# Moving the first FFN's low-rank pieces ahead of the weight splits on ScalarE, and the reciprocal root between two dequantisings on GpSimd

## The chip, the cores and the metric

The kernel runs on all 8 cores of one Trainium2 chip, each on its own two of the 16 batch entries; no core waits for another. The metric is the device time in microseconds of the slowest core, so a change counts only as far as it moves the core that ends last. TensorE is called PE here, VectorE DVE, ScalarE ACT, GpSimd POOL and SyncE SP, as in the profile.

## The reference, cut to what matters

Each core has an input x of 128 rows (2 batch entries x 64 channels) by 512. Four residual layers follow each other:

```
x = x + tanh(g_xattn[0]) * attention0(layernorm(x), ctx)        # softmax(q k) v
x = x + tanh(g_ffn[0])   * ffn0(layernorm(x))                   # x @ kernel + bias + low-rank
x = x + tanh(g_xattn[1]) * attention1(layernorm(x), ctx, ctx)   # 8 heads
x = x + tanh(g_ffn[1])   * ffn1(layernorm(x))                   # x @ (int8 weights * scales)^T + bias
```

The low-rank term of ffn0 is `B_mixed (A_mixed x) + B_shared (A_shared x)`, with the mixed pair chosen from 16 by a gate. The weights of ffn1 are 512 x 512 int8 numbers with one scale for each 64 of them. A layernorm divides by the root of the variance over the 512 columns.

## The kernel before, in words

One core holds its 128 x 512 activations whole. The rows are the partitions; the 512 columns are cut into four chunks of 128 (`k`), and some results into two halves. Everything is written out by hand: five instruction streams, one for each engine, in a fixed order, joined by semaphores. Nothing is planned or reordered at run time, so an instruction that waits holds all that stand behind it in its own stream. SP issues all loads at the start, in the order in which they are needed; the last is `q_scale` (L272, 1 MB), the scales of ffn1 spread out to the size of the weights.

**The first FFN.** The layernorm is never applied to the input of the matmul. The kernel multiplies the raw transposed activations `x1t` with the weights (`under_kernel(h, k)`, L528: half `h` of the outputs, chunk `k` of the contraction) and corrects afterwards: the mean enters as one more row of a low-rank product (`under_lora(h)`, L531), and the reciprocal root of the variance as a scale on the result (`rstd_g`, L756). `x1t` is written by eight additions of DVE (L711); the last four follow the second reciprocal (L707), when the second batch entry's attention is ready. For that low-rank product PE computes

- the column sums of A, `a_sum` (L522, four matmuls with a vector of ones), which ACT copies out of PSUM (L342);
- the column sums of the dense weights (L526) and of the low-rank product (L548), into four single-row pieces of PSUM, which ACT copies, negated, into the last row of `b_stack` (L360, "the row pieces");
- `z = A^T x1` with the mean as its 65th row (L542), which ACT copies out as `zt` (L356).

PE's order around the change: `a_sum` (L522), dense column sums (L526), `under_kernel(0, 0)`, four transpositions for the row statistics (L539), `z` (L542), low-rank column sums (L548), `under_kernel(0, 1..3)`, `under_kernel(1, 0)`, `under_lora(0)`, `under_kernel(1, 1..3)`, `under_lora(1)`. DVE forms mean and variance from the transposed-back activations (L741 to L672), POOL the reciprocal root (`inverse_root(1)`, L849), DVE scales it (L747), dequantises two weight chunks, and only then adds the FFN's result (L756), takes the statistics of the sum (L759 to L672) and, after `inverse_root(2)` on POOL, scales the next query weights (`wq_s`, L763), with which the second attention begins.

**The weights of the second FFN** are prepared in the same stretch. Four chunks `w1[k]` are dequantised, chunks 1 and 2 by POOL (L902), 0 and 3 by DVE (L737). Each is then split into a high part (ACT, `weight_high`, L351) and a low part (POOL, `weight_low`, L896: it needs that chunk's high part), in the order 1, 2, 0, 3 (`W_ORDER`). POOL's stream is

```python
            dequantise(1)
            dequantise(2)
            weight_low(0)
            inverse_root(1)
            weight_low(1)
            weight_low(2)
            weight_low(3)
            inverse_root(2)
```

and ACT's is: `a_sum` out, `bias_g` (L346), high part of chunk 1, high part of chunk 2, `zt`, row pieces, high parts of chunks 0 and 3, then the second attention's work.

Of the kernel before, what the change touches and what calls it, by code (L numbers as in the profile page):

```python
# [63 lines left out]
def flamingo_pair(nc, a, out):  # L64
    with ExitStack() as ctx:
        def sb(name, shape, dt=F32):
            return ctx.enter_context(nc.sbuf_tensor(name, shape, dt))

        def sem(name):
            return ctx.enter_context(nc.semaphore(name))  # L70
# [76 lines left out]
        rec = sb("rec", [P, PB, KC])  # L147
        bv0_g = sb("bv0_g", [P, P])
        xbt = sb("xbt", [P, KC, P])
        x1t = sb("x1t", [P, KC, P])  # L150

        gate_select = sb("gate_select", [P, LORA_PARTS, R])
        a_rows = sb("a_rows", [LROWS, T // 2])
        a_sum = sb("a_sum", [LROWS, 1])
        kern_half = sb("kern_half", [P, 2, T])
        kern_sum = sb("kern_sum", [P, T])
        zt = sb("zt", [LROWS + 1, P])
        y0 = sb("y0", [P, T])  # L160
        x2 = sb("x2", [P, T])
        x2b = sb("x2b", [P, T])
# [52 lines left out]
        num_ready, rec_done, xbt_done, x1t_done = sem("num_ready"), sem("rec_done"), sem("xbt_done"), sem("x1t_done")  # L215
        select_done, mix_ready, a_rows_done, b_done = sem("select_done"), sem("mix_ready"), sem("a_rows_done"), sem("b_done")
        a_ready, a_done, u0_done = sem("a_ready"), sem("a_done"), sem("u0_done")
        a_sum_ready, a_sum_done, kern_added = sem("a_sum_ready"), sem("a_sum_done"), sem("kern_added")
        u0_ready, z_ready, z_done = sem("u0_ready"), sem("z_ready"), sem("z_done")
        x1_ready, y0_done = sem("x1_ready"), sem("y0_done")  # L220
        f0_ready, x2_done, x2b_done = sem("f0_ready"), sem("x2_done"), sem("x2b_done")
# [57 lines left out]
        def _(act):  # L279
# [58 lines left out]
            for k in (1, 2):  # L338
                A(q_f32[:, k - 1, :], q8[:, k, :], ACT.Copy).then_inc(q_f32_done, 1)  # L339

            act.wait_ge(a_sum_ready, 1)
            A(a_sum[:], bank[5][0:LROWS, 0:1], ACT.Copy).then_inc(a_sum_done, 1)  # L342

            act.wait_ge(rows_in, 16)
            for i, g in enumerate((GF0, GF1)):
                A(bias_g[:, i, :], bias_rows[:, i, :], ACT.Copy, scale=tg[:, g:g + 1]).then_inc(bias_done, 1)  # L346
# [3 lines left out]
                act.wait_ge(*w1_made[k])  # L350
                A(w1_hi[:, k, :], w1[:, k, :], ACT.Copy).then_inc(w1_hi_done, 1)  # L351

            weight_high(W_ORDER[0])
            weight_high(W_ORDER[1])
            act.wait_ge(z_ready, 1)
            A(zt[:], bank[2][0:LROWS + 1, 0:P], ACT.Copy).then_inc(z_done, 1)  # L356

            act.wait_ge(u0_ready, 1)
            for k in range(KC):
                A(b_stack[LROWS:LROWS + 1, cols(k)], bank[6][R * k:R * k + 1, 0:P], ACT.Copy, scale=-1.0).then_inc(u0_done, 1)  # L360

            weight_high(W_ORDER[2])
            weight_high(W_ORDER[3])

            act.wait_ge(mv_done[2], 1)
            for h in range(2):
# [29 lines left out]
        def _(pe):  # L396
# [119 lines left out]
            weighted_values(1, 2, 5)  # L516
            weighted_values(1, 3, 6).then_inc(num_ready, 1)

            pe.wait_ge(share_a_in, 16)
            pe.wait_ge(a_done, 1)  # L520
            for k in range(KC):
                last = mm(bank[5][0:LROWS, 0:1], a_t[:, k, 0:LROWS], ones[:, 0:1], start=(k == 0), stop=(k == KC - 1))  # L522
            last.then_inc(a_sum_ready, 1)
            pe.wait_ge(kern_added, 3)
            for k in range(KC):
                mm(bank[6][R * k:R * k + 1, 0:P], ones[:, 0:1], kern_sum[:, cols(k)], start=True, stop=False)  # L526
# [10 lines left out]
            for k in range(KC):  # L537
                pe.wait_ge(x1t_done, KC + k + 1)
                last = turn(bank[4][:, cols(k)], x1t[:, k, :], ident)  # L539
            last.then_inc(x1_ready, 1)  # L540
            for k in range(KC):
                last = mm(bank[2][0:LROWS + 1, 0:P], a_t[:, k, :], x1t[:, k, :], start=(k == 0), stop=(k == KC - 1))  # L542
            last.then_inc(z_ready, 1)
            pe.wait_ge(a_sum_done, 1)
            pe.wait_ge(b_done, 2)
            pe.wait_ge(share_b_in, 16)
            for k in range(KC):
                last = mm(bank[6][R * k:R * k + 1, 0:P], a_sum[:], b_stack[0:LROWS, cols(k)], start=False, stop=True)  # L548
            last.then_inc(u0_ready, 1)
            for k in range(1, KC):  # L550
                under_kernel(0, k)
            under_kernel(1, 0)
            pe.wait_ge(z_done, 1)
            pe.wait_ge(u0_done, KC)
            under_lora(0)
            for k in range(1, KC):
# [286 lines left out]
        @block.gpsimd  # L843
        def _(pool):
            g = nc.gpsimd

            def inverse_root(i):
                pool.wait_ge(eps_done[i], 1)
                g.tensor_tensor(rstd[i][:], var_eps[i][:], neg_half[:], ALU.pow).then_inc(rstd_done[i], 1)  # L849

            g.memset(pack_a[C:P, :], 0.0).then_inc(pack_a_zero, 1)
            pool.wait_ge(pack_a_zero, 1)
            g.memset(neg_half[:], -0.5)
            g.memset(a_t[:, :, LROWS:LROWS + 1], 1.0 / T)
            g.memset(ones[:], 1.0)
            g.memset(ones_r[:].bitcast(F32), 1.0)
            g.memset(v0[:, :, :, C:V1C], 1.0).then_inc(ones_done, 1)
            pool.wait_ge(ones_done, 1)

            g.memset(qa[C:QROWS].bitcast(F32), 0.0).then_inc(qa_zero, 1)  # L860
            pool.wait_ge(qa_zero, 1)


            pool.wait_ge(ca_done, 1)
            g.tensor_tensor(cb[0:C, 0, :], ctx1[0:C, :], ca[0:C, 0, :].bitcast(F32), ALU.subtract).then_inc(cb_lo_done, 1)

            def query_low(b):
                pool.wait_ge(q_full_done, b + 1)
                pool.wait_ge(qa_done, b + 2)
                g.tensor_tensor(qb[C:P, b, :], q_full[:, b, :], qa[0:C, b, :].bitcast(F32), ALU.subtract).then_inc(qb_lo_done, 1)  # L870

            pool.wait_ge(cb_lo_done, 1)
            inverse_root(0)
            pool.wait_ge(rstd_done[0], 1)
            query_low(0)
            pool.wait_ge(qb_lo_done, 1)
            pool.wait_ge(cb_hi1_done, 1)
            g.tensor_tensor(cb[0:C, 1, :], ctx1[C:P, :], cb[C:P, 1, :].bitcast(F32), ALU.subtract).then_inc(cb_lo_done, 1)
            pool.wait_ge(cb_lo_done, 2)
            query_low(1)  # L880
            pool.wait_ge(qb_lo_done, 2)

            pool.wait_ge(xt_inn, 16)
            pool.wait_ge(bv0_done, 1)
            g.tensor_tensor(xbt[:], xt_in[:], bv0_g[:].unsqueeze(1).broadcast_to([P, KC, P]), ALU.add).then_inc(xbt_done, 1)  # L885

            pool.wait_ge(kern_in, 16)
            for i in range(2):
                g.tensor_tensor(kern_half[:, i, :], kern[:, 2 * i, :], kern[:, 2 * i + 1, :], ALU.add).then_inc(kern_added, 1)  # L889
            pool.wait_ge(kern_added, 2)  # L890
            g.tensor_tensor(kern_sum[:], kern_half[:, 0, :], kern_half[:, 1, :], ALU.add).then_inc(kern_added, 1)

            def weight_low(n):
                k = W_ORDER[n]
                pool.wait_ge(w1_hi_done, n + 1)
                g.tensor_tensor(w1_lo[:, k, :], w1[:, k, :], w1_hi[:, k, :].bitcast(F32), ALU.subtract).then_inc(w1_lo_done, 1)  # L896

            def dequantise(k):

                pool.wait_ge(q_f32_done, k)  # L900
                pool.wait_ge(scale_in, 16)
                g.tensor_tensor(w1[:, k, :], q_f32[:, k - 1, :], q_scale[:, k, :], ALU.mult).then_inc(w1_pool_done, 1)  # L902

            dequantise(1)
            dequantise(2)
            weight_low(0)
            inverse_root(1)
            weight_low(1)
            weight_low(2)
            weight_low(3)  # L910
            inverse_root(2)
            pool.wait_ge(bias_done, 2)
            for h in range(2):
                pool.wait_ge(x3_done, h + 1)
                g.tensor_tensor(y3[:, HALF[h]], x3[:, HALF[h]], bias_g[:, 1, HALF[h]], ALU.add).then_inc(y3_done, 1)  # L915
            inverse_root(3)
# [68 lines left out]
```

## Time and profile before

| | us |
|---|---|
| median of 3 runs | 53.7 (53.69 to 55.49) |
| the profiled execution | 53.91 |
| its span, slowest core (5) | 52.0 |
| its span, fastest cores (0 and 4) | 50.1 |
| busy on core 5: PE / DVE / ACT / POOL | 45.5 / 28.3 / 24.5 / 23.0 |

The span runs from the first to the last instruction on a core; 1.91 us of the profiled execution's time lie around it. Busy time says how long an engine had an instruction in work. Times in a timeline count from the start of that core's span. In timeline rows and in the chain the first number is the start, the second the length; a row with "x4" merges four instructions, and back-to-back instructions overlap by up to 0.1 us, so the starts tell the pace.

### The profile page before, as it was taken

To read this page: it belongs to the slowest core of one execution; us is meant where nothing else is said; L and a number is where in the kernel's file an instruction comes from. 1 tells how busy PE (TensorE), PEld (TensorE's weight loads), DVE (VectorE), ACT (ScalarE), POOL (GpSimd) and SP (SyncE) were. 2 spreads that over 40 slices of the span, in tenths; PEclk is the share of its full clock that TensorE was granted. 3 is DMA by queue.
4 is the path that set the end of the run, shared out by engine and by line. 5 is a ranking of instruction groups with operands and counts; after the bars stand their busy time and mean duration, and the time that the engine had idled before them with its cause. 6 is when DMAs were issued, how large, how long until landed. Compare 5 with 4: busy or idle time off the path is not lost.

```text
span 52.0 us, 996 instructions; the slowest of 8 cores (50.1 to 52.0 us)
## 1 busy us (share of the span) xinstructions
PE 45.5 (88%) x378; PEld 33.4 (64%) x378; DVE 28.3 (54%) x70; ACT 24.5 (47%) x54; POOL 23.0 (44%) x31
## 2 busy tenths in 40 slices
PE   4997996999999999999999954999799989999700
PEld 2334354397798986699976914893378579689500
DVE  2403999999020008442748407996447580799730
ACT  1907399857970762044091594363365935140000
POOL 5801809995036009990009999279500000482000
PEclk9999999999999999999999999999999999999999
DMA  0299899999999899995100000000000000000032
GB/s 0 50 320 196 272 306 148 239 384 257 249 317 315 258 314 367 319 372 249 63 13 0 0 0 0 0 6 0 13 0 0 0 6 0 13 0 0 0 103 98
DMA packets 2965, 6.82 MB, mean 131 GB/s; under 512 B 816, under 2 KB 1392, under 8 KB 2704
## 3 DMA queue, kind: packets, MB, share of 16 engines
q1 hardware_dynamic: 2672, 6.36, 41.2%
q10 hardware_dynamic: 288, 0.39, 2.4%
q8 instruction: 3, 0.05, 0.4%
q14 instruction: 2, 0.02, 0.1%
HBM read 6.49 MB, written 0.26 MB: 130 GB/s over the span
## 4 chain that ended last, share of the span: by engine, by line
DMA 31%; SPq 19%; PE 15%; POOL 14%; DVE 9%; ACT 4%; issue 3%; POOLq 0%; DVEq 0%
DMA q_scale<-in_q_scale 31%; POOL w_lo L896 7%; POOL w L902 5%; PE banks L643 5%; SPq L264 4%; PE banks L612 3%; DVE w L737 3%; SPq L271 3%; PE banks L620 3%; ACT prob L378 2%; PE banks L580 2%; POOL rstd L849 2%; DVE x L840 2%; SPq L268 2%; SPq L266 1%
## 5 line engine op out<-in xcount | busy, mean ns | idle before, releaser
L461 PEld LDWEIGHTS banks<-v,prob 128*128 128x128 f32 x64 | 7.7, 191 | 0.7 <-issue 0.4
L461 PE MATMUL banks<-v,prob 128*128 128x65 f32 x64 | 7.9, 274 | 0.0
L406 PE MATMUL banks<-const-bfloat16-1.0 128*128 128x512 bf16 (+1 forms) x16 | 5.9, 481 | 0.8 <-PEq L981 0.8
L896 POOL TENSOR_TENSOR w_lo<-w,w_hi 128x512 fp32r<-128x512 f32 x4 | 5.0, 1265 | 1.3 <-ACT w_hi L351 1.3
L324 ACT ACTIVATE prob<-banks 128x512 f32<-128x512 f32 (+1 forms) x6 | 4.2, 739 | 2.8 <-PE banks L446 2.7
L915 POOL TENSOR_TENSOR y<-x,bias_g 128x256 f32<-128x256 f32 x2 | 1.4, 729 | 7.8 <-DVE x L808 7.8
L689 DVE TENSOR_REDUCE neg_max<-banks 128x2 f32<-128x1024 f32 x4 | 4.6, 1213 | 0.0
L902 POOL TENSOR_TENSOR w<-q_f,q_scale 128x512 f32<-128x512 f32 x2 | 2.5, 1266 | 4.0 <-DMA q_scale<-in_q_scale 4.0
L406 PEld LDWEIGHTS banks<-const-bfloat16-1.0 128*128 128x128 bf16 x16 | 1.8, 124 | 3.6 <-issue 3.6
L529 PE MATMUL banks<-kern,x1t 128*128 128x256 f32 x16 | 4.2, 392 | 0.0
L351 ACT ACTIVATE w_hi<-w 128x512 fp32r<-128x512 f32 x4 | 2.5, 632 | 3.3 <-POOL w L902 1.7
L889 POOL TENSOR_TENSOR kern_half<-kern 128x512 f32<-128x512 f32 x2 | 2.5, 1273 | 3.0 <-DMA kern<-in_kern 3.0
L445 PE MATMUL banks<-qa,ca 128*128 128x512 f32 x8 | 3.4, 429 | 0.0
L529 PEld LDWEIGHTS banks<-kern,x1t 128*128 128x128 f32 x16 | 2.9, 189 | 0.8 <-issue 0.4
L707 DVE RECIPROCAL rec<-banks 128x4 f32<-128x4 f32 x2 | 0.4, 184 | 5.2 <-PE banks L461 5.2
L446 PE MATMUL banks<-qb,cb 128*128 128x512 f32 x8 | 3.2, 394 | 0.0
L849 POOL TENSOR_TENSOR rstd<-var_eps,neg_half 128x1 f32<-128x1 f32 x4 | 2.2, 554 | 1.8 <-ACT qa L302 1.6
L431 PE MATMUL banks<-ca,qa 128*128 128x512 f32 x8 | 2.4, 422 | 0.4 <-ACT q_full L298 0.4
L870 POOL TENSOR_TENSOR qb<-q_full,qa 64x512 fp32r<-64x512 f32 x2 | 2.6, 1284 | 0.2
L339 ACT ACTIVATE q_f<-q_words 128x512 f32<-128x512 int8 x2 | 1.1, 622 | 3.1 <-DMA q_words<-in_q_words 3.1
L885 POOL TENSOR_TENSOR xbt<-xt_in,bv_g 128x512 f32<-128x512 f32 x1 | 1.3, 1276 | 2.8 <-DMA xt_in<-in_xt 2.8
L532 PE MATMUL banks<-b_stack,zt 65*128 65x256 f32 x4 | 1.3, 398 | 1.4 <-ACT b_stack L360 1.4
(135 smaller groups left out, 97.7 us busy)
## 6 DMA issues: line engine op xcount, KB each, us to landing
lora_ab<-in_lora_ab SPq DMA_DIRECT2D x4, 512.0 KB, 8.3
kern<-in_kern SPq DMA_DIRECT2D x1, 1024.0 KB, 13.8
q_scale<-in_q_scale SPq DMA_DIRECT2D x1, 1024.0 KB, 16.2
bias_rows<-in_bias_rows SPq DMA_DIRECT2D x1, 512.0 KB, 15.0
pack_c<-in_pack_c SPq DMA_DIRECT2D x1, 321.0 KB, 15.1
ctx<-in_ctx ACTq DMA_DIRECT2D x1, 256.0 KB, 3.4
x_in<-in_x SPq DMA_DIRECT2D x1, 256.0 KB, 3.7
xt_in<-in_xt SPq DMA_DIRECT2D x1, 256.0 KB, 10.1
```

The costliest lines, as they stand in the source:

```text
L324: A(prob[:, b, 2 * g + j.start:2 * g + j.stop, :], pair(b, g)[:, j, :], ACT.Exp).then_inc(exp_done, 1)
L406: mm(bank[b][:, 0:width], idle_stationary, idle_moving[:, 0:width], start=True, stop=True)
L445: mm(pair(b, g)[:, j, :], ca[:, b, cols(c)], qa[:, b, :], start=True, stop=False)
L446: last = mm(pair(b, g)[:, j, :], cb[:, b, cols(c)], qb[:, b, :], start=False, stop=True)
L461: last = mm(bank[b][:, k * V1C:k * V1C + V1C], prob[:, b, c, cols(k)], v0[:, c, b, :], start=(c == 0 and k == 0), stop=(c == KC - 1 and k ...
L529: return mm(f0_part[h], x1t[:, k, :], kern[:, k, FFN_PART[h]], start=(k == 0), stop=False)
L643: done = mm(f1_part[h], moved[:, k, :], part[:, k, FFN_PART[h]], start=(first and k == 0), stop=(last and k == KC - 1))
L689: v.tensor_reduce(neg_max[:, b, 2 * g:2 * g + 2], pair(b, g)[:], AX.X, ALU.max, negate=True).then_inc(max_done, 1)
L849: g.tensor_tensor(rstd[i][:], var_eps[i][:], neg_half[:], ALU.pow).then_inc(rstd_done[i], 1)
L870: g.tensor_tensor(qb[C:P, b, :], q_full[:, b, :], qa[0:C, b, :].bitcast(F32), ALU.subtract).then_inc(qb_lo_done, 1)
L896: g.tensor_tensor(w1_lo[:, k, :], w1[:, k, :], w1_hi[:, k, :].bitcast(F32), ALU.subtract).then_inc(w1_lo_done, 1)
L902: g.tensor_tensor(w1[:, k, :], q_f32[:, k - 1, :], q_scale[:, k, :], ALU.mult).then_inc(w1_pool_done, 1)
```

## The change

Five edits, all around the first FFN:

1. The matmuls for `a_sum` (L522) and its copy (L342) go. `x1t` gets a 129th column of ones in each chunk (one more GpSimd memset at the start), so that the `z` matmuls give the column sums of A as a 129th column; `zt` becomes 129 wide, and the low-rank column sums (L548) take that column.
2. PE's waits on the shared A and on `a_done` move from ahead of L522 to ahead of `z`.
3. `under_kernel(0, 1)` moves ahead of the low-rank column sums, which now wait for `zt`.
4. On ACT, `zt` and the row pieces stand ahead of all four high parts.
5. On POOL, `inverse_root(1)` stands between `dequantise(1)` and `dequantise(2)`; it stood after `weight_low(0)`.

```diff
-        x1t = sb("x1t", [P, KC, P])
+        x1t_one = sb("x1t", [P, KC, P + 1])
+        x1t = x1t_one[:, :, 0:P]
...
-        zt = sb("zt", [LROWS + 1, P])
+        zt = sb("zt", [LROWS + 1, P + 1])
@@ ScalarE
-            act.wait_ge(a_sum_ready, 1)
-            A(a_sum[:], bank[5][0:LROWS, 0:1], ACT.Copy).then_inc(a_sum_done, 1)
...
-            weight_high(W_ORDER[0])
-            weight_high(W_ORDER[1])
             act.wait_ge(z_ready, 1)
-            A(zt[:], bank[2][0:LROWS + 1, 0:P], ACT.Copy).then_inc(z_done, 1)
+            A(zt[:], bank[2][0:LROWS + 1, 0:P + 1], ACT.Copy).then_inc(z_done, 1)
             act.wait_ge(u0_ready, 1)
             for k in range(KC):
                 A(b_stack[LROWS:LROWS + 1, cols(k)], ...).then_inc(u0_done, 1)
-            weight_high(W_ORDER[2])
-            weight_high(W_ORDER[3])
+            for k in W_ORDER:
+                weight_high(k)
@@ TensorE
-            pe.wait_ge(share_a_in, 16)
-            pe.wait_ge(a_done, 1)
-            for k in range(KC):
-                last = mm(bank[5][0:LROWS, 0:1], a_t[:, k, 0:LROWS], ones[:, 0:1], ...)
-            last.then_inc(a_sum_ready, 1)
...
+            pe.wait_ge(share_a_in, 16)
+            pe.wait_ge(a_done, 1)
             for k in range(KC):
-                last = mm(bank[2][0:LROWS + 1, 0:P], a_t[:, k, :], x1t[:, k, :], ...)
+                last = mm(bank[2][0:LROWS + 1, 0:P + 1], a_t[:, k, :], x1t_one[:, k, :], ...)
             last.then_inc(z_ready, 1)
-            pe.wait_ge(a_sum_done, 1)
+            under_kernel(0, 1)
+            pe.wait_ge(z_done, 1)
             pe.wait_ge(b_done, 2)
             pe.wait_ge(share_b_in, 16)
             for k in range(KC):
-                last = mm(bank[6][R * k:R * k + 1, 0:P], a_sum[:], b_stack[0:LROWS, cols(k)], ...)
+                last = mm(bank[6][R * k:R * k + 1, 0:P], zt[0:LROWS, P:P + 1], b_stack[0:LROWS, cols(k)], ...)
             last.then_inc(u0_ready, 1)
-            for k in range(1, KC):
+            for k in range(2, KC):
                 under_kernel(0, k)
             under_kernel(1, 0)
-            pe.wait_ge(z_done, 1)
             pe.wait_ge(u0_done, KC)
             under_lora(0)
@@ GpSimd
+            g.memset(x1t_one[:, :, P:P + 1], 1.0)
...
             dequantise(1)
+            inverse_root(1)
             dequantise(2)
             weight_low(0)
-            inverse_root(1)
             weight_low(1)
```

## Rows read from the trace of the kernel before

**Rows 1.** The cores' spans, with the mean granted TensorE clock.
```profile
core 0: 50.1 us, clock 1.000
core 5: 52.0 us, clock 1.000
core 7: 51.6 us, clock 1.000
```

**Rows 2.** The chain of waits of core 5: start, length, what.
```profile
11.03 16.16 DMA q_scale<-in_q_scale
...
33.38 0.64 ACT w_hi L351
...
37.12 0.30 DVE wq_s L763
```

**Rows 3.** Timeline of core 5, GpSimd.
```profile
1.08 0.11 POOL L854 MEMSET a_t<- 128x4 f32 x1
...
4.99 1.26 POOL L865 TENSOR_TENSOR cb<-ctx,ca 64x512 fp32r<-64x512 f32 x1 [2.47 <-ACT ca L287]
...
27.33 2.49 POOL L902 TENSOR_TENSOR w<-q_f,q_scale 128x512 f32<-128x512 f32 x2 [3.96 <-DMA q_scale<-in_q_scale]
29.78 1.27 POOL L896 TENSOR_TENSOR w_lo<-w,w_hi 128x512 fp32r<-128x512 f32 x1
31.00 0.56 POOL L849 TENSOR_TENSOR rstd<-var_eps,neg_half 128x1 f32<-128x1 f32 x1
31.53 1.27 POOL L896 TENSOR_TENSOR w_lo<-w,w_hi 128x512 fp32r<-128x512 f32 x1
34.09 2.50 POOL L896 TENSOR_TENSOR w_lo<-w,w_hi 128x512 fp32r<-128x512 f32 x2 [1.29 <-ACT w_hi L351]
36.55 0.54 POOL L849 TENSOR_TENSOR rstd<-var_eps,neg_half 128x1 f32<-128x1 f32 x1
```

**Rows 4.** Timelines of core 0, GpSimd and VectorE.
```profile
25.00 2.50 POOL L902 TENSOR_TENSOR w<-q_f,q_scale 128x512 f32<-128x512 f32 x2 [2.58 <-DMA q_scale<-in_q_scale]
...
35.21 0.29 DVE L763 TENSOR_SCALAR wq_s<-pack_c,rstd 128x128 f32<-128x128 f32 x1 [1.04 <-POOL rstd L849]
```

**Rows 5.** Timelines of core 7, GpSimd and VectorE.
```profile
26.92 2.50 POOL L902 TENSOR_TENSOR w<-q_f,q_scale 128x512 f32<-128x512 f32 x2 [4.16 <-DMA q_scale<-in_q_scale]
...
25.79 0.18 DVE L707 RECIPROCAL rec<-banks 128x4 f32<-128x4 f32 x1 [0.95 <-PE banks L461]
...
28.69 0.15 DVE L672 TENSOR_SCALAR var_eps<-mean_var 128x1 f32<-128x1 f32 x1
...
36.73 0.28 DVE L763 TENSOR_SCALAR wq_s<-pack_c,rstd 128x128 f32<-128x128 f32 x1 [1.05 <-POOL rstd L849]
```

**Rows 6.** Timeline of core 5, TensorE's matmuls.
```profile
25.43 0.63 PE L522 MATMUL banks<-ones,a_t 128*64 128x1 f32 x8
...
26.31 0.70 PE L529 MATMUL banks<-kern,x1t 128*128 128x256 f32 x2
...
27.29 1.04 PE L542 MATMUL banks<-x1t,a_t 128*65 128x128 f32 x8
28.25 0.40 PE L548 MATMUL banks<-b_stack,a_sum 64*1 64x128 f32 x8
28.58 1.99 PE L529 MATMUL banks<-kern,x1t 128*128 128x256 f32 x8
31.95 0.67 PE L532 MATMUL banks<-b_stack,zt 65*128 65x256 f32 x2 [1.38 <-ACT b_stack L360]
```

**Rows 7.** Timelines of core 5, VectorE and ScalarE.
```profile
25.53 0.18 DVE L707 RECIPROCAL rec<-banks 128x4 f32<-128x4 f32 x1 [0.27 <-PE banks L461]
25.75 0.86 DVE L711 SCALAR_TENSOR_TENSOR x1t<-banks,rec,xbt 128x64 f32<-128x64 f32 x4
...
34.72 0.47 DVE L756 SCALAR_TENSOR_TENSOR x<-banks,rstd_g,y 128x256 f32<-128x256 f32 x1
...
35.93 0.15 DVE L672 TENSOR_SCALAR var_eps<-mean_var 128x1 f32<-128x1 f32 x1
...
30.67 1.14 ACT L360 ACTIVATE b_stack<-banks 1x128 f32<-1x128 f32 x4
```

**Rows 8.** The instructions of L737 on core 5: shortest, median, longest in ns.
```profile
L737 DVE TENSOR_TENSOR w<-q_words,q_scale x2: 678/1146/1614, 31.7 to 33.3; 128x512 f32<-128x512 int8 x2
```

More of the change, by code:

```diff
@@ L149, in flamingo_pair @@
         xbt = sb("xbt", [P, KC, P])
-        x1t = sb("x1t", [P, KC, P])
+        x1t_one = sb("x1t", [P, KC, P + 1])
+        x1t = x1t_one[:, :, 0:P]
         gate_select = sb("gate_select", [P, LORA_PARTS, R])
         a_rows = sb("a_rows", [LROWS, T // 2])
-        a_sum = sb("a_sum", [LROWS, 1])
         kern_half = sb("kern_half", [P, 2, T])
         kern_sum = sb("kern_sum", [P, T])
-        zt = sb("zt", [LROWS + 1, P])
+        zt = sb("zt", [LROWS + 1, P + 1])
         y0 = sb("y0", [P, T])
@@ L217, in flamingo_pair @@
         a_ready, a_done, u0_done = sem("a_ready"), sem("a_done"), sem("u0_done")
-        a_sum_ready, a_sum_done, kern_added = sem("a_sum_ready"), sem("a_sum_done"), sem("kern_added")
+        kern_added = sem("kern_added")
         u0_ready, z_ready, z_done = sem("u0_ready"), sem("z_ready"), sem("z_done")
@@ L517, in _ @@
             weighted_values(1, 3, 6).then_inc(num_ready, 1)
-            pe.wait_ge(share_a_in, 16)
-            pe.wait_ge(a_done, 1)
-            for k in range(KC):
-                last = mm(bank[5][0:LROWS, 0:1], a_t[:, k, 0:LROWS], ones[:, 0:1], start=(k == 0), stop=(k == KC - 1))
-            last.then_inc(a_sum_ready, 1)
             pe.wait_ge(kern_added, 3)
@@ L531, in under_lora @@
             def under_lora(h):
-                mm(f0_part[h], zt[:], b_stack[:, FFN_PART[h]], start=False, stop=True).then_inc(f0_ready, 1)
+                mm(f0_part[h], zt[:, 0:P], b_stack[:, FFN_PART[h]], start=False, stop=True).then_inc(f0_ready, 1)
             pe.wait_ge(kern_in, 16)
@@ L540, in _ @@
             last.then_inc(x1_ready, 1)
+            pe.wait_ge(share_a_in, 16)
+            pe.wait_ge(a_done, 1)
             for k in range(KC):
-                last = mm(bank[2][0:LROWS + 1, 0:P], a_t[:, k, :], x1t[:, k, :], start=(k == 0), stop=(k == KC - 1))
+                last = mm(bank[2][0:LROWS + 1, 0:P + 1], a_t[:, k, :], x1t_one[:, k, :], start=(k == 0), stop=(k == KC - 1))
             last.then_inc(z_ready, 1)
-            pe.wait_ge(a_sum_done, 1)
+            under_kernel(0, 1)
+            pe.wait_ge(z_done, 1)
             pe.wait_ge(b_done, 2)
@@ L547, in _ @@
             for k in range(KC):
-                last = mm(bank[6][R * k:R * k + 1, 0:P], a_sum[:], b_stack[0:LROWS, cols(k)], start=False, stop=True)
+                last = mm(bank[6][R * k:R * k + 1, 0:P], zt[0:LROWS, P:P + 1], b_stack[0:LROWS, cols(k)], start=False, stop=True)
             last.then_inc(u0_ready, 1)
-            for k in range(1, KC):
+            for k in range(2, KC):
                 under_kernel(0, k)
             under_kernel(1, 0)
-            pe.wait_ge(z_done, 1)
             pe.wait_ge(u0_done, KC)
```

## The prediction

> **What bounds the kernel now.** I read the spans of the cores first, then the chain of waits of the slowest, then the timelines of three cores around the first FFN.
>
> The spans [rows 1] differ by 1.9 us, so one core, 5, sets the metric. Its chain [rows 2] says by what: `q_scale` lands at 27.2. Its GpSimd timeline [rows 3] goes on from there: two dequantisings, a low part, the root at 31.00, a low part, an idle 1.29 for a high part (ACT makes it at 33.38, behind DVE's L737), two low parts, root 2, and `wq_s` at 37.12. From there to the end every core takes the same: 52.0 - 37.12 = 14.88 on core 5, 51.6 - 36.73 = 14.87 on core 7, 50.1 - 35.21 = 14.89 on core 0 [rows 1, 2, 4, 5]. So **the start of `wq_s` on the worst core decides**, and nothing behind it is touched by the change.
>
> Two things run towards that start. One is the landing of `q_scale`, q, read as the start of L902: `wq_s` starts at q + 9.79 on core 5 [rows 2, 3] and q + 9.81 on core 7 [rows 5]. The other is the end of the first attention, read as the second reciprocal's start, r: 25.53 on core 5 [rows 7], 25.79 on core 7 [rows 5], the latest of the eight. Core 0 has q = 25.00 [rows 4]; 9.8 behind it would be 34.8, but `wq_s` starts at 35.21: there r already limits.
>
> **The change, step by step, on core 5.**
>
> *The sums of A.* Without L522 PE is free at 25.43 for the dense sums [rows 6], but `under_kernel(0, 0)` needs the first piece of `x1t`: 25.75 + 0.28 (the length of one of four additions that overlap to span 0.86 [rows 7]) and 0.09, my estimate, to get to PE: 26.12 instead of 26.31. `z` starts 0.98 behind it as before [rows 6], at 27.10, and ends at 28.14. The 129th column is 1/128 of 1.04, 0.01. The moved waits are met already: L522 ran behind them at 25.43. The added memset is 128x4; such a one takes 0.11, inside POOL's 2.47 of waiting before L865 [rows 3]; without that cover it would cost the 0.11. ACT's dropped copy of `a_sum` lay in idle time.
>
> *Row pieces.* `zt` copies from 28.17 to 28.42. PE does `under_kernel(0, 1)` meanwhile: `z` start + 0.96 is 28.06, and a quarter of 1.99 brings 28.55 [rows 6], so the new wait on `zt` costs nothing, by a margin of 0.1. The low-rank sums end 0.40 later, at 28.95; the pieces run from 28.98 to 30.12 (1.14 [rows 7]). PE has three `under_kernel` to do until 30.35, so its stall of 1.38 at L532 [rows 6] goes. That alone is worth nothing: before, DVE took the FFN's result only after L737.
>
> *What is queued behind.* All four high parts now stand behind the pieces. The first starts at 30.06, takes 0.63 (0.64 in the chain [rows 2]) and lets POOL begin its first low part 0.07 behind, at 30.76, which is r + 5.23 whatever q is. Before, it began at 29.78 [rows 3]. This is the price of the edit: the low parts are now tied to r.
>
> *The root.* POOL's first dequantising ends at 28.58; the variance is there (core 7's at 28.69 + 0.15 [rows 5], core 5's 0.26 earlier, as its r). Root 28.58 to 29.11, second dequantising to 30.36. DVE's L737 can start at 29.31 (0.73 behind the root's start, as 31.73 to 31.00) instead of 31.73. What is late next is POOL: four low parts at a pace of 1.23 (34.09 to 36.55 for two [rows 3]) are 4.92, and from root 2 to `wq_s` it is 0.57. Without interference: 30.76 + 4.92 + 0.57 = 36.25, or r + 10.72. On core 7, now the worst, 36.51. The FFN's own path is covered: `under_lora(1)` ends by 30.35 + 2 x 0.67 + 3 x 0.50 = 33.2, and from the start of the second half's sum to its variance it is 1.36 (34.72 to 36.08 [rows 7]), which makes 34.6, some 1.1 us before POOL needs it.
>
> *Interference of L737 and POOL.* This is the unknown. The two equal L737 took 1614 and 678 ns [rows 8]. The long one began at 31.73, while POOL's L896 ran until 32.80 [rows 3], and ended 0.54 after it. So DVE waits out a whole POOL instruction. No row shows POOL waiting for DVE: behind that L896 POOL had nothing to do. The bounds: POOL loses nothing, or the whole of each L737, 2 x 0.68 = 1.36. I take it that the use is exclusive both ways, since the nearest row shows an instruction waited out, not shared. Then on core 7: root from 28.65 (variance), second dequantising 29.18 to 30.43, first L737 until 30.97, the second from 30.90 until 31.58. The first fits in ahead of the low parts (31.02), the second stands in their way: POOL starts at 31.51, **0.49 late**. `wq_s`: 31.51 + 4.92 + 0.57 = 37.00. On core 5 the same sum is 31.44 + 5.49 = 36.93.
>
> The Trainium skill ("SBUF — State Buffer", Who interferes with whom) states that a VectorE instruction with two SBUF inputs contends with a GpSimd instruction that reads SBUF, and that whoever issues first holds the shared pair for the whole instruction. By that rule the sum is the 37.00 above; by the row alone, which shows only DVE as the loser, it could be 36.51. The trace agrees in the one direction it shows (1614 against 678 ns).
>
> **Sum.** The worst core's `wq_s` goes from 37.12 (core 5, by q) to 37.00 (core 7, by r): -0.12 of the profiled 53.91, so 53.79. The median is 0.21 under that execution; 53.7 - 0.12 is about **53.6 us**, -0.2%. Cores that were early get later: core 0 by over 1 us from its 35.21, which costs nothing while it isn't the worst.
>
> **Rivals.**
>
> *A. POOL is not held up by L737.* For it: no L896, L902 or root in this trace is longer than its kind. Against: none of them was issued while such a DVE instruction was at work. `wq_s` at 36.51, -0.61: 53.1 us.
>
> *B, slower: DVE starves.* If POOL's first low part wins against the second L737, and POOL keeps winning between its back-to-back low parts, L737 (chunk 3) waits until POOL runs dry after three of them: on core 7 31.02 + 3.69 = 34.71, L737 done 0.54 later. DVE's queue is in order, so the FFN's sum stands behind it: from the end of L737 (33.3 + 0.68 [rows 8]) to the variance at 36.08 it was 2.1 us, which makes 37.4, and `wq_s` follows at 38.0, +0.9: 54.6 us. It decides as soon as POOL gets two low parts in before DVE one. For it: on core 5 the low part is due at 30.76, before the first L737 has ended (30.90). Against: on core 7 the second L737 comes first (30.90 against 31.02).
>
> *C. `q_scale` later than in this execution.* Before grows as q + 9.8; after is q + 1.25 + 0.53 + 1.25 + 5.49 = q + 8.5, with the held part 9.0. Past q = 28 the gain is 0.8 to 1.3: 52.4 to 52.9 us. Against: 27.33 is the latest of eight, and the median is shorter than the profiled run, not longer.
>
> *D, slower: `q_scale` earlier or r later in the timed runs, or a lower clock.* If the 0.21 is all an earlier q, the time after stays 53.79, +0.1. PE also idles some 1.8 us ahead of `wq_s`, where L532's 1.38 left the clock at 1.000 [rows 1, 6]. A fall of it would cost perhaps another 1 us on the matmuls behind.
>
> **Chances.** Forecast 0.55; A 0.22; B 0.12; C 0.06; D beyond its first 0.1 us 0.05. The range takes in A at 53.1 with a little room and reaches B's lower edge: 52.9 to 54.5. The forecast's own range is 53.4 to 53.9. Two per cent, about what a measurement of this kernel tells from no change, is 1.07 us: under 52.63 lie only C's better half and an A with an earlier r, 0.07; over 54.77 half of B and the clock case, 0.08; within, 0.85.
>
> **What would show each step.** The cores' spans draw together, and the worst is one with a late r. The `zt` copy starts near r + 2.64, with the row pieces ahead of every high part, and there is no idle time at L532. The root starts near 28.6. The first low part starts at r + 5.2 (A) or r + 5.7 (forecast), and one L737 is longer than 1 us and ends 0.54 after a POOL instruction. If the second L737 ends before 32, A or the forecast holds; if past 34, B. Root 2 waits for POOL's own queue, not for the variance. I am wrong altogether if `wq_s` minus r is not between 10.5 and 11.4, or if the stretch behind `wq_s` is no longer 14.9.

## The result, and the profile after

The changed kernel takes 55.61 us in the median of 4 runs (55.4 to 56.1), the kernel before 53.87 (53.69 to 55.49); the ratio is 1.0364 with an interval of 1.0244 to 1.0484. It is **3.6% slower**, where 53.6 us and a range up to 54.5 were forecast. Executions in which one half of the chip ran over 1% longer at a lower clock, or that took over 1.5% more than the fastest of their kernel, are left out of the ratios with intervals, but not of the medians.

The spans of the eight cores in the changed kernel's profile, which took 55.4 us, with the mean granted TensorE clock:

```profile
core 0: 51.9 us, clock 1.000
core 1: 52.6 us, clock 0.960
core 2: 53.3 us, clock 1.000
core 3: 53.3 us, clock 0.968
core 4: 51.5 us, clock 1.000
core 5: 52.2 us, clock 0.961
core 6: 53.5 us, clock 0.968
core 7: 53.3 us, clock 1.000
```

They did not draw together, and they are long in two kinds: cores 1, 3, 5 and 6 have a lower clock, cores 2 and 7 have not. The table takes each span apart as the prediction did. r is the start of the second reciprocal, the column `wq_s` the start of that instruction, both from the VectorE timeline of that core; the last column is the span less that start.

| core | r | `wq_s` | `wq_s` - r | behind `wq_s` |
|---|---|---|---|---|
| 0 | 25.54 | 36.81 | 11.27 | 15.1 |
| 1 | 25.69 | 36.96 | 11.27 | 15.6 |
| 2 | 27.17 | 38.45 | 11.28 | 14.9 |
| 3 | 25.74 | 37.02 | 11.28 | 16.3 |
| 4 | 25.36 | 36.64 | 11.28 | 14.9 |
| 5 | 25.26 | 36.53 | 11.27 | 15.7 |
| 6 | 25.80 | 37.08 | 11.28 | 16.4 |
| 7 | 26.86 | 38.14 | 11.28 | 15.2 |

The middle is as forecast: `wq_s` comes 11.28 behind r on every core, where the forecast had 11.21 (37.00 - 25.79), and doesn't depend on `q_scale` there. Both ends are not as forecast. The stretch behind it, the constant 14.9 of before, is up to 16.4; and r, taken to be 25.79 at worst, is 27.17.

Four timelines of core 6, the slowest (GpSimd, ScalarE, VectorE, TensorE; start, length, what, and in brackets the idle time ahead):

```profile
26.09 1.27 POOL L895 TENSOR_TENSOR w<-q_f,q_scale 128x512 f32<-128x512 f32 x1 [2.92 <-DMA q_scale<-in_q_scale]
28.78 0.56 POOL L841 TENSOR_TENSOR rstd<-var_eps,neg_half 128x1 f32<-128x1 f32 x1 [1.43 <-DVE var_eps L664]
29.30 1.27 POOL L895 TENSOR_TENSOR w<-q_f,q_scale 128x512 f32<-128x512 f32 x1
31.16 5.38 POOL L889 TENSOR_TENSOR w_lo<-w,w_hi 128x512 fp32r<-128x512 f32 x4 [0.58 <-ACT w_hi L348]
...
29.28 1.15 ACT L355 ACTIVATE b_stack<-banks 1x128 f32<-1x128 f32 x4 [0.52 <-PE banks L541]
30.45 2.19 ACT L348 ACTIVATE w_hi<-w 128x512 fp32r<-128x512 f32 x4
...
34.16 0.15 DVE L664 TENSOR_SCALAR var_eps<-mean_var 128x1 f32<-128x1 f32 x1
37.08 0.29 DVE L755 TENSOR_SCALAR wq_s<-pack_c,rstd 128x128 f32<-128x128 f32 x1 [2.77 <-POOL rstd L841]
...
35.36 0.39 PE L401 MATMUL banks<-const-bfloat16-1.0 128*128 128x512 bf16 x1
37.42 2.04 PE L572 MATMUL banks<-wq_s,x_neg 128*128 128x128 f32 x8 [1.68 <-DVE wq_s L755]
```

The root starts at 28.78, the row pieces stand ahead of the high parts, and the variance is ready at 34.31 while GpSimd is still in its low parts. All of that is the forecast. The last row isn't: the eight matmuls that take `wq_s` (L572, the "q1 matmuls") need 2.04 behind an idle time of 1.68. On every core of the kernel before they needed 1.16, here on core 5:

```profile
37.47 1.16 PE L580 MATMUL banks<-wq_s,x_neg 128*128 128x128 f32 x8 [0.27 <-DVE wq_s L763]
```

Core 6 of the changed kernel by stretches (busy time of TensorE, granted clock, DMA share, GB/s):

```profile
35.60:37.40 1.80, 0.15 (x1) 1.00 0.04 9
37.40:40.60 3.20, 3.18 (x37) 0.51 0.00 0
40.60:43.20 2.60, 2.48 (x24) 0.94 0.01 3
```

The granted clock is 1.00 while TensorE waits and 0.51 as soon as it works again: the lower level, 1.2 GHz, for some 3 us. That costs core 6 about 1.5 us (16.4 against 14.9). I call this a fall of the clock. In the four timed executions 16 of the 32 cores have a mean clock of 0.97 or less.

Core 2 shows the other kind. GpSimd's order and all that follows are as forecast there, but the core runs late from the first microseconds. TensorE at the start, core 2, then core 4, which is in time:

```profile
4.87 0.66 PE L409 MATMUL banks<-pack_a 128*128 128x65 f32 x2 [0.52 <-DMA pack_a<-in_pack_a]
...
6.02 1.97 PE L418 MATMUL banks<-ctx,m_sb 64*65 64x256 f32 x8
```

```profile
4.17 0.66 PE L409 MATMUL banks<-pack_a 128*128 128x65 f32 x2
...
5.33 1.10 PE L418 MATMUL banks<-ctx,m_sb 64*65 64x256 f32 x8
```

Data came 0.7 later to core 2, and L418 took 1.97 instead of 1.10. In all profiles of this case, every core with L418 (L423 before) at 1.97 has r at 26.7 or more; all others lie at 26.3 or less, mostly 24.8 to 25.9. I call this a late start. Its matmuls one by one, on core 2 and on core 4 (ns, shortest, median, longest):

```profile
L418 PE MATMUL banks<-ctx,m_sb x8: 627/631/687, 6.0 to 7.4; 64*65 64x256 f32 x8
L418 PE MATMUL banks<-ctx,m_sb x8: 376/376/453, 5.3 to 6.1; 64*65 64x256 f32 x8
```

The granted clock is recorded as 1.00 on both; e11_before_start below shows what the two lengths mean.

### The profile page after: what moved, and what is told of

It is laid out like the page before. It is cut to its first block, busy times and chain, and to the rows that moved or that the text cites. A ratio compares the mean times of both kernels' runs of the same rounds, so it can differ in the third digit from the quotient of the medians.

```text
span 53.5 us, 979 instructions; the slowest of 8 cores (51.5 to 53.5 us)
## 1 busy us (share of the span) xinstructions
PE 46.8 (88%) x370; PEld 34.2 (64%) x370; DVE 28.6 (53%) x70; ACT 24.4 (46%) x53; POOL 23.6 (44%) x32
## 4 chain that ended last, share of the span: by engine, by line
PE 70%; POOL 11%; ACT 6%; DVE 5%; issue 2%; DVEq 0%
PE banks L456 14%; POOL w_lo L889 10%; PE banks L401 9%; PE banks L635 5%; PE banks L572 4%; PE banks L440 4%; PE banks L502 3%; PE banks L441 3%; PE banks L418 3%; PE banks L604 3%; PE banks L612 2%; PE banks L426 2%; PE banks L594 2%; PE banks L581 2%; PE banks L519 2%; ACT b_stack L355 2%
## 5 line engine op out<-in xcount | busy, mean ns | idle before, releaser
L401 PE MATMUL banks<-const-bfloat16-1.0 128*128 128x512 bf16 (+1 forms) x16 | 6.3, 509 | 0.8 <-PEq L974 0.8
L401 PEld LDWEIGHTS banks<-const-bfloat16-1.0 128*128 128x128 bf16 x16 | 1.9, 129 | 3.9 <-issue 3.9
L895 POOL TENSOR_TENSOR w<-q_f,q_scale 128x512 f32<-128x512 f32 x2 | 2.5, 1268 | 2.9 <-DMA q_scale<-in_q_scale 2.9
L572 PE MATMUL banks<-wq_s,x_neg 128*128 128x128 f32 x8 | 2.0, 437 | 1.7 <-DVE wq_s L755 1.7
L572 PEld LDWEIGHTS banks<-wq_s,x_neg 128*128 128x128 f32 x8 | 1.7, 323 | 2.0 <-DVE wq_s L755 2.0
```

The costliest lines, as they stand in the source:

```text
L401: mm(bank[b][:, 0:width], idle_stationary, idle_moving[:, 0:width], start=True, stop=True)
L572: last = mm(q1_half[c // 2][:, cols(c % 2)], x2_neg[:, cols(c)], wq1_s[:], start=(c == 2), stop=(c % 2 == 1))
```

## The experiments

**Theory 1**: the order now ties `wq_s` to r, and uncovers two costs: TensorE's idle time ahead of `wq_s`, behind which its clock falls, and the late starts, which before were hidden behind `q_scale`. A keep-warm matmul (`keep_warm(count, bank)`, L401) multiplies constants into a bank that nobody reads at that time; it only keeps TensorE at work. **Rivals**: only r is late; the change itself makes r late; the cost is in the new first-FFN code. Medians stand against the kernel before on the same chip.

| kernel | median us | kernel before |
|---|---|---|
| e1_warm | 54.86 (53.87 to 55.03) | 53.85 |
| e2_no_warm | 55.64 (55.18 to 55.97) | 53.85 |
| e3_one_input | 54.58 (54.33 to 54.70) | 53.85 |
| e4_root2_early | 53.23 (52.62 to 53.76) | 53.85 |
| e5_scale_on_act | 52.79 (51.78 to 52.84) | 53.73 |
| e6_highs_first | 57.22 (55.95 to 57.73) | 53.73 |
| e7_root_only | 55.89 (55.47 to 56.91) | 53.73 |
| e8_pieces_only | 57.59 (56.96 to 57.77) | 53.73 |
| e9_both_warm | 54.27 (54.06 to 55.53) | 53.88 |
| e10_scale_and_start | 52.32 (52.13 to 52.59) | 53.88 |
| e11_before_start | 54.28 (53.72 to 59.52) | 53.88 |
| e12_before_again | 53.79 (one run) | 53.88 |

**e12_before_again**, the kernel before, unchanged.

> The kernel before, unchanged, for a second profile. Theory (a late r is not made by the change but shown by it): 1 of 8 cores may have L423 at 1.97 and r over 26.7, with the span still that of a core with late q_scale; on every core wq_s is the later of q + 9.8 and r + 9.9 within 0.1. If the change makes the late r: no core over 25.9.

Measured: five of eight cores had a late start, and on all eight `wq_s` is the later of q + 9.8 and r + 9.9 within 0.1. The slowest is core 1, with a span of 52.0. Its VectorE and GpSimd timelines:

```profile
27.22 0.18 DVE L707 RECIPROCAL rec<-banks 128x4 f32<-128x4 f32 x1 [1.22 <-PE banks L461]
37.11 0.29 DVE L763 TENSOR_SCALAR wq_s<-pack_c,rstd 128x128 f32<-128x128 f32 x1 [1.04 <-POOL rstd L849]
...
26.16 2.49 POOL L902 TENSOR_TENSOR w<-q_f,q_scale 128x512 f32<-128x512 f32 x2 [3.24 <-DMA q_scale<-in_q_scale]
```

r = 27.22 and `wq_s` at r + 9.89, span 52.0, time 53.79: the same span and nearly the same time as in the first profile [rows 1], where no core started late and `q_scale` set the end. So the late start isn't made by the change, and the kernel before pays next to nothing for it at this r. The changed kernel has r + 11.28 in place of r + 9.89, so at this r it must be 1.39 slower. This is the half of the result that one profile of before could not show.

**e1_warm**: TensorE kept busy ahead of `wq_s`.

```diff
             pe.wait_ge(x2_done, 2)
-            keep_warm(1, 7)
+            keep_warm(8, 7)
```

> The changed kernel with eight keep-warm matmuls instead of one behind x2, ahead of the wait for wq_s (about 8 x 0.22 = 1.7 us of the 2.1 us in which TensorE has nothing else). Theory 1 (the clock: in the changed kernel's profile four of eight cores, 1, 3, 5 and 6, fall to half the clock behind the idle 1.68 ahead of wq_s, and their stretch behind wq_s is 15.6 to 16.4 us instead of 14.9): no core falls, the stretch is 14.9 on all, wq_s stays at r + 11.3, and the time drops by about the 1 to 1.5 us that the worst core paid, to 53.9 to 54.4. Theory 2 (only r is late, as on cores 2 and 7 of that profile): the time stays at 55.4 to 55.8.

Measured: 54.86, 0.75 under the changed kernel. No core fell in that place; on core 3 the stretch that had 0.51 on core 6 of the changed kernel now reads (second row):

```profile
35.40:37.40 2.00, 1.94 (x9) 1.00 0.00 0
37.40:40.60 3.20, 3.14 (x46) 1.00 0.00 0
```

The stretch behind `wq_s` was 14.9 to 15.2, `wq_s` at r + 11.25 to 11.27. The median missed the expected 53.9 to 54.4 by 0.5. In the profiled run of 54.72 core 1 had a late start (r = 26.77, L418 1.97). In the two runs of 55.0 one core took 53.1 or 53.2 at a clock of 1.000, as a late start would make it; they weren't profiled. In the fourth no core passed 52.1, and it took 53.87, the time of the kernel before. So the clock costs 1.5 us between the fastest runs (55.40 against 53.87), and 0.75 in the median, where late starts take its place. No core of the four runs has a mean clock under 0.989. Theory 1 holds, and no rival has room for this.

**e2_no_warm**: the single `keep_warm(1, 7)` there taken out.

> The changed kernel without the one keep-warm matmul ahead of wq_s, so that TensorE idles some 2.0 to 2.4 us there instead of 1.7. Theory 1 (clock): more cores fall than four of eight, and the time is that of the changed kernel or up to 0.3 us longer, as its worst core falls in nearly every run already. Theory 2 (r alone): nothing changes, 55.4 to 55.8 and the same share of cores at a mean clock of 1.000.

Measured: 55.64, as the changed kernel. All eight cores idled 2.04; two fell (mean clocks 0.958 and 0.968, stretch 15.6 and 16.2), where more than four were expected. In the four runs together 17 of 32 cores have a mean clock of 0.97 or less, against 16 of 32 in the changed kernel, so the longer idle time didn't make more cores fall. The worst of eight is a fallen one all the same.

**e9_both_warm**: e1_warm and two more half-width keep-warm matmuls at the very start.

```diff
             keep_warm(7, 0)
-            keep_warm(2, 0, T // 2)
+            keep_warm(4, 0, T // 2)
```

> The changed kernel with both causes covered: eight keep-warm matmuls ahead of wq_s, and two more half-width ones at the very start (some 0.4 us at the low clock, into the idle time ahead of the first data). In the profiles so far 8 of 80 cores ran L418/L423 in 1.97 instead of 1.08 us and then had r at 26.7 to 27.2 instead of 24.8 to 25.9. Theory (two causes: the clock's fall ahead of wq_s, and the late r that the changed kernel exposes because wq_s is tied to r + 11.3): no core has L418 at 1.97, r stays under 26.1, the stretch behind wq_s is 14.9, and the time is 53.7 to 54.1, the forecast of no change. If the late r has another cause than the clock at the start: one core in most runs still has r over 26.7 and the time is that of e1_warm, 54.9.

Measured: 54.27, ratio 1.0035 (1.0005 to 1.0066) to before: **the forecast of no change, once both costs are covered**. No core of the profile started late (r 25.2 to 26.3, not all under the 26.1 expected), and the stretch behind `wq_s` is 14.9 to 15.2. No core of the ten runs has a mean clock under 0.993. In two of the ten one core took 53.5 or 53.6 at a clock of 1.000, as a late start would make it, against three in four runs of e1_warm. Core 6 of it (the GpSimd chain with q = 27.47) had `wq_s` at r + 11.57, so late `q_scale` still adds 0.3 on such a core. That some 0.2 to 0.4 remain is more than the -0.1 forecast; the slowest core of the profile, 2, has r = 26.26, 0.47 above the 25.79 of the forecast.

**e11_before_start**: the same start edit on the kernel before.

> The kernel before with the same two half-width matmuls at the start. Theory (its wq_s hangs on q + 9.8, and r + 9.9 is covered even at r = 27.2): nothing changes, 53.5 to 53.9. If the kernel before paid for late r too: 0.3 us or more faster.

Measured: ratio 1.0039 (0.9988 to 1.009): no gain, as expected, though the median of 54.28 is above the range given. One core started late here nevertheless (core 6, L423 1.97, r = 27.22). So the start edit makes late starts rarer at best: 1 core in 24 of the three profiles with it, 13 in 88 of the eleven without, five of these in one profile; chance could make this difference.

This profile also shows what the lengths of a late start mean. Core 5 lost its clock in the first FFN, in a stretch that TensorE's rows fill and with no wait ahead. By stretches, and then L529 inside the second one and behind it:

```profile
24.00:27.00 3.00, 3.00 (x34) 1.00 0.20 82
27.00:30.20 3.20, 3.20 (x14) 0.50 0.00 0
...
L529 PE MATMUL banks<-kern,x1t x1: 631/631/631, 27.2 to 27.2; 128*128 128x256 f32 x1
L529 PE MATMUL banks<-kern,x1t x13: 377/379/483, 30.7 to 33.8; 128*128 128x256 f32 x13
```

An fp32 matmul of 256 columns takes 631 ns at a granted clock of 0.50 and 377 to 379 at 1.00. L418 has 256 columns too, with 64 rows in place of 128, and takes 631 on the late core and 376 on the other. By these lengths a late core's L418 ran at the 1.2 GHz level, though the record of the clock says 1.00 there.

The kernel before isn't free of falls either. In its 33 timed runs beside the experiments, 44 of 264 cores have a mean clock of 0.97 or less, in 25 of the runs. In the one profile that the prediction had, none has.

**e8_pieces_only**: the kernel before with only ScalarE's new order.

```diff
-            weight_high(W_ORDER[0])
-            weight_high(W_ORDER[1])
             act.wait_ge(z_ready, 1)
...
-            weight_high(W_ORDER[2])
-            weight_high(W_ORDER[3])
+            for k in W_ORDER:
+                weight_high(k)
```

> The kernel before with one edit, zt and the row pieces ahead of all high parts on ScalarE. GpSimd's first low part waits until r + 5.4, the root stands behind it, L737 and the FFN's sum behind that: wq_s at r + 12.2, while TensorE is through at about r + 9.9 and idles over 2.5 us. Theory (clock): most cores fall to half the clock there, the stretch behind wq_s is 15.6 or more on them, and the time is 56.0 to 57.0. Rival (idle time does not lower the clock, r alone is late): the stretch is 14.9 on all cores and the time 54.9 to 55.4.

Measured: 57.59, ratio 1.0676 (1.0567 to 1.0786), slower than expected. All eight cores fell (mean clocks of 0.939 to 0.968), their stretch behind `wq_s` is 15.6 to 16.3, and `wq_s` starts at r + 12.4 on seven; the eighth, core 2, lost its clock in the first FFN as well. Over the five runs 39 of 40 cores have a mean clock of 0.97 or less. Core 3, TensorE:

```profile
37.89 1.90 PE L578 MATMUL banks<-wq_s,x_neg 128*128 128x128 f32 x8 [1.83 <-DVE wq_s L761]
```

The rival's 14.9 on all cores is refuted.

**e7_root_only**: the kernel before with only the root moved.

```diff
             dequantise(1)
+            inverse_root(1)
             dequantise(2)
             weight_low(0)
-            inverse_root(1)
```

> The kernel before with one edit, inverse_root(1) between the two dequantisings on GpSimd. L737 then runs some 2 us earlier, but the FFN's sum waits for under_lora, which waits for ScalarE's row pieces behind the second high part (until r + 7): what is late next is TensorE, q1 matmuls at r + 12.1 or q + 10.5. Both theories: within 0.3 us of before, 53.6 to 54.1, no idle time over 1.4 and no fall of the clock ahead of wq_s.

Measured: 55.89, ratio 1.0389 (1.0295 to 1.0482). A miss of 1.8 us, and of the same kind as the prediction's: the path was right (the q1 matmuls at r + 12.14 to 12.15 on seven cores, whatever their r), the worst r was not. Cores 5 and 7 started late (r = 26.79 and 27.09) and ended at 53.4 and 53.7. Core 2 lost its clock in another place, behind the row pieces. Its stretches and the matmuls there:

```profile
30.60:32.80 2.20, 0.19 (x1) 1.00 0.00 0
32.80:36.00 3.20, 3.19 (x9) 0.59 0.03 8
...
32.81 0.67 PE L532 MATMUL banks<-b_stack,zt 65*128 65x256 f32 x2 [2.02 <-ACT b_stack L360]
33.32 2.69 PE L529 MATMUL banks<-kern,x1t 128*128 128x256 f32 x6
```

L529's six take 2.69 instead of 1.46 behind 2.02 of idle time. Core 2 was the slowest, at 54.0.

**e6_highs_first**: the changed kernel with ScalarE's old order.

> The changed kernel with ScalarE's order undone (the high parts of chunks 1 and 2 ahead of zt and the row pieces); the sums of A, TensorE's order and the root's place stay changed. The low-rank row then comes late: second high part until about r + 5.3, pieces until r + 7, under_lora(1) until r + 9.5, TensorE busy until r + 12.4. Theory (clock and r): no idle time over 1 us ahead of wq_s, so no core falls there, the stretch behind the q1 matmuls is as before, and the time is 54.0 to 54.6: slower than before by TensorE's later work, but a good 1 us under the changed kernel. Rival (what costs is the new first-FFN code, not the order): 55.4 or more.

Measured: 57.22, a clear miss. The expectation counted an idle time ahead of `wq_s` and forgot the one it makes itself: the low-rank sums now need `zt`, which stands behind the second high part. Core 0, TensorE by stretches:

```profile
28.30:31.00 2.70, 0.17 (x8) 1.00 0.00 0
31.00:34.00 3.00, 3.00 (x16) 0.61 0.02 5
```

Seven of eight cores fell there, and `wq_s` came at r + 13.46 instead of 11.81 on the one that didn't. By its number the run fits the rival ("55.4 or more") and not the theory. The trace puts the cost down to the order all the same: core 7, which has the same new code and kept its clock, ended at 52.5, the seven others at 53.5 to 55.3. Over the four runs 27 of 32 cores have a mean clock of 0.97 or less. The orders on ScalarE and GpSimd need each other: with ScalarE's alone (e8_pieces_only), or all but ScalarE's (e6_highs_first), the kernel is slower than with the whole change; with GpSimd's alone (e7_root_only, ratio 1.0389) it is as slow as with the whole (1.0364). No run has the edits on the sums of A by themselves.

**e3_one_input**: e1_warm with VectorE's dequantising reading one tensor. The scales of these two chunks are left out.

```diff
-                v.tensor_tensor(w1[:, k, :], q8[:, k, :], q_scale[:, k, :], ALU.mult)...
+                v.tensor_scalar(w1[:, k, :], q8[:, k, :], 0.01, None, ALU.mult)...
```

> As e1_warm, with VectorE's two dequantisings of the second FFN's weights reading one SBUF tensor (the int8 weights times a constant; their scales are left out). If two inputs in SBUF are what makes VectorE and GpSimd wait for each other: no L729 over 0.7 us, all four low parts take 1.27 instead of a mean of 1378 ns, wq_s comes 0.4 us earlier, at r + 10.8, and the time is 0.4 us under e1_warm. If the 0.4 us is something else (ScalarE's high parts, the weights' order): wq_s stays at r + 11.3 and the time that of e1_warm.

In the changed kernel GpSimd's four low parts and VectorE's two L729 took (ns, shortest, median, longest; core 6):

```profile
L889 POOL TENSOR_TENSOR w_lo<-w,w_hi x4: 1267/1268/1706, 31.2 to 35.3; 128x512 fp32r<-128x512 f32 x4
L729 DVE TENSOR_TENSOR w<-q_words,q_scale x2: 679/1148/1618, 29.5 to 31.0; 128x512 f32<-128x512 int8 x2
```

and in e3_one_input, core 3:

```profile
L889 POOL TENSOR_TENSOR w_lo<-w,w_hi x4: 1264/1270/1273, 32.1 to 35.8; 128x512 fp32r<-128x512 f32 x4
L729 DVE TENSOR_SCALAR w<-q_words x2: 415/884/1352, 30.5 to 31.8; 128x512 f32<-128x512 int8 x2
```

Measured: `wq_s` at r + 10.84, 0.43 earlier, and no low part over 1.28: GpSimd had been held 0.44 by VectorE, the direction that no row of before showed. But the reason given in the expectation is half refuted: the one-input form still waited out a GpSimd instruction (1352 against 415). It got out of GpSimd's way because it is shorter, not because it doesn't compete: the second L729 is through at 32.16, and the first low part starts at 32.13. The time, 54.58, is 0.3 under e1_warm.

**e4_root2_early**: the second root ahead of the last two low parts.

```diff
             weight_low(1)
+            inverse_root(2)
             weight_low(2)
             weight_low(3)
-            inverse_root(2)
```

> The changed kernel with the second FFN's root (inverse_root(2)) ahead of the last two low parts on GpSimd. In the changed kernel the variance is there at r + 8.5 and the root waits until r + 10.7 for GpSimd's own queue. Theory: root at r + 8.6, wq_s at about r + 9.2, TensorE idle for less than 0.5 us, no core's clock falls, and TensorE's own work up to r + 9.9 becomes the bound: the q1 matmuls start at r + 10.0 instead of r + 11.6. Time 53.9 - 1.6, 52.0 to 52.6 us, faster than the kernel before. If instead the low parts that come later delay the weight sums or the last matmuls, the stretch behind wq_s grows by what is gained and the time stays at 53.7 or more.

Measured: 53.23, above the 52.0 to 52.6 expected, and 52.62 in the profiled run. `wq_s` started at r + 9.17, 2.1 earlier, and no core fell ahead of it; but the q1 matmuls came at r + 10.5, not 10.0, and the stretch behind `wq_s` grew to 15.9. One row of core 7 says why:

```profile
34.89 1.28 DVE L755 TENSOR_SCALAR wq_s<-pack_c,rstd 128x128 f32<-128x128 f32 x1 [0.66 <-POOL rstd L841]
...
34.83 2.49 POOL L889 TENSOR_TENSOR w_lo<-w,w_hi 128x512 fp32r<-128x512 f32 x2
```

The same instruction took 0.29 where GpSimd was idle. It waited out the first of the two low parts. In the two runs of 53.75 one core took 52.0 at a clock of 1.000, as a late start would make it.

**e5_scale_on_act**: e4_root2_early with `wq_s` on ScalarE.

The first addition stands ahead of `zt`, the second behind `x2_neg`.

```diff
+            act.wait_ge(pack_c_in, 16)
+            A(wq1_p[:], wq1_t, ACT.Copy, scale=-(float(E) ** -0.5)).then_inc(wq1_p_done, 1)
...
+            act.wait_ge(wq1_p_done, 1)
+            act.wait_ge(rstd_done[2], 1)
+            A(wq1_s[:], wq1_p[:], ACT.Copy, scale=rstd[2][:]).then_inc(wq1_done, 1)
...
-            dve.wait_ge(rstd_done[2], 1)
-            v.tensor_scalar(wq1_s[:], wq1_t, rstd[2][:], -(float(E) ** -0.5), ALU.mult, ALU.mult).then_inc(wq1_done, 1)
```

> e4_root2_early, with wq_s made by ScalarE (the constant multiplied in ahead of zt, where ScalarE idles, then one copy with the root as its scale) instead of VectorE. In e4_root2_early VectorE's wq_s took 1.28 instead of 0.29 us, as GpSimd's low part ran beside it, and the q1 matmuls started at r + 10.5. If that is the two engines' exclusive use of SBUF: ScalarE's wq_s takes 0.4, the q1 matmuls start at r + 10.0, when TensorE is through with its own work, and the time is 0.5 us under e4_root2_early, about 52.7. If the 1.28 has another cause (the root's late landing): no gain.

Measured: 52.79 in the median, near the 52.7 expected, and 51.78 in the profiled run, in which no core started late; the other three took 52.8. Core 0, ScalarE and TensorE:

```profile
34.48 0.40 ACT L370 ACTIVATE wq_s<-wq_p,rstd 128x128 f32<-128x128 f32 x1
...
35.03 1.07 PE L580 MATMUL banks<-wq_s,x_neg 128*128 128x128 f32 x8 [0.16 <-ACT wq_s L370]
```

The q1 matmuls start at r + 9.78, 0.7 earlier than in e4_root2_early, right behind TensorE's own work.

**e10_scale_and_start**: e5_scale_on_act with the start edit of e9_both_warm.

> e5_scale_on_act with the same two half-width matmuls at the start. e5_scale_on_act was profiled at 51.78 with no late core and timed at 52.79 in the median. Theory (late r is the rest): 51.8 to 52.3, faster than the kernel before by 2.5 to 3.5 per cent. If late r is not cured: 52.8 as before.

Measured: 52.32, just above the 51.8 to 52.3 expected. The ratio to the kernel before is 0.9668 (0.9593 to 0.9744): **3.3% faster than before, and by the medians (52.32 to 55.61) 5.9% faster than the changed kernel**. No core started late; what sets `wq_s` is r + 9.2 on seven cores, and `q_scale` on one (core 2, q = 27.57, `wq_s` at r + 10.06).

## Why the prediction was wrong

- *"The start of `wq_s` on the worst core decides, and nothing behind it is touched by the change."* **This is the first step that failed.** The step reasoned by instructions, and none of them changed; but the idle time ahead of them did. e1_warm prices it at 0.75 in the median, and at 1.5 between the fastest runs, as core 6's profile does. It is also what the prediction had named as the sign of being wrong altogether: the stretch was no longer 14.9. The case stood among the rivals (D) with a chance inside 0.05 and an extra of "perhaps 1 us", on the argument that 1.38 of idle time had left the clock at 1.000 [rows 6]. One stall, on two cores of one profile, is no bound from above: the kernel before has such falls in 25 of 33 other runs. The Trainium skill ("TensorE: Matmul & The Clock Gate", Part 1: The HAM clock gate) says that the throttled clock is the default and activity releases it. Core 6 agrees: 0.51 behind 1.68 of waiting, and full again after some 3 us of work. Core 5 of e11_before_start doesn't fit it: there the clock fell to 0.50 while TensorE was at work.
- *"25.79 on core 7, the latest of the eight"*, carried on as the worst r. **The second step that failed.** The sum needed the worst r over the runs, and took the worst r of one. What made it invisible is in the prediction's own formula: before, `wq_s` is the later of q + 9.8 and r + 9.9, so an r of 27.2 hides behind a `q_scale` of 27.3. The change trades q + 9.8 for r + 11.3, and then r's own spread counts in full. Covering it in part moved the median by 0.59 (54.86 to 54.27).
- The path from r to `wq_s`: 11.21 forecast, 11.28 measured. The gain at the sums of A, the stall that goes at L532, the wait on `zt` that costs nothing, the root at 28.6 (28.78) and GpSimd's queue as the next bound all came as written, within 0.2 us. The first low part started at r + 5.36; neither mark of the last paragraph (5.2 or 5.7) was right, since the time for which GpSimd is held lies inside its instruction, not ahead of it. Rival C's path for a late `q_scale`, q + 8.5 to q + 9.0, was too short: the two such cores of e9_both_warm have `wq_s` at q + 9.4.
- The interference of L737 and GpSimd: 0.49 forecast, 0.44 (1706 against 1268 ns), with L729 at 1618 against the forecast's 1614. Rival A is refuted, and so is B: on core 6 the second L729 ended before 32, and every core has its `wq_s` at r + 11.3. What the Trainium skill says on it ("SBUF — State Buffer", Who interferes with whom) holds in both directions here.
- The sum: 37.08 + 14.87 + 1.9 = 53.85 for core 6 without the clock's fall, against 53.79 forecast. e9_both_warm measures 54.27 for this case, with a worst r of 26.26 in place of 25.79.

The shares, from medians and in this order: 55.61 to 54.86 by the clock, 54.86 to 54.27 by late starts, and 0.4 (0.2 by e9_both_warm's own ratio) that stay. The order matters, as the time is that of the slowest core, and not the sum of what the cores pay. What the rest of 0.4 is wasn't taken apart; r = 26.26 on the slowest core of the profile is enough for all of it.

**Open.** Why the clock falls on some cores and not on others isn't settled, and it isn't the length of the wait alone. By mean clock, 16 of 32 cores fell with a wait of some 1.67, 17 of 32 with 2.04 (e2_no_warm), 27 of 32 in e6_highs_first with one of 2.57, and 39 of 40 in e8_pieces_only with one of 1.83. It fell on core 5 of e11_before_start with no wait ahead. Filling the wait, however, removed the falls: none of the 144 cores in the runs of e1_warm, e3_one_input and e9_both_warm has a mean clock under 0.989. Open too is why some cores reach the full clock later than L418. It was always a core whose first data came late (L418 from 5.58 on), but not each such core, and one had it in spite of the start edit.

## What to carry to other kernels

When a change moves the deciding chain from one source to another, here from a load to the end of the attention, price it at the new source's worst value over several profiles and all cores; a value that the old chain covered tells nothing of itself. Where the change makes TensorE wait longer, look at the matmuls behind the gap, not only at the gap, and fill it. And put a one-column root, or whatever else lets an idle engine go on, ahead of bulk work in a queue as soon as its input can be there: in the changed kernel that one move brought `wq_s` 2.1 us forward, where the five edits had moved it from one source to another. It wasn't run on the kernel before, where core 5 would gain less than 0.5: its variance is ready at 36.08, and root 2 starts at 36.55 [rows 3, 7].

## What the runs showed of the hardware

- Behind a gap of 1.67 us in TensorE's work four of eight cores went to the 1.2 GHz level for some 3 us; on core 6 eight 128x128 matmuls took 2.04 instead of 1.16 us. Eight keep-warm matmuls in the gap removed this on every core.
- The clock can fall without a gap: core 5 of e11_before_start went from 1.00 to 0.50 at 27.0 while TensorE was at work.
- VectorE and GpSimd hold each other up in both directions, until the other's instruction ends: a GpSimd subtraction 1706 instead of 1268 ns, a VectorE scaling of 128x128 1276 instead of 290, and a VectorE product of an int8 tensor with a constant 1352 instead of 415.
- The recorded clock isn't to be trusted at the start of a kernel: L418 took 631 ns a matmul on a late core and 376 on core 4, both with the clock recorded at 1.00, and 631 and 377 to 379 are the lengths of such a matmul at 0.50 and 1.00.
